# LoRA rows for each batch element: from masked sums on VectorE to an indirect DMA out of a DRAM table

## What was changed

The three adapters' stacked rows, with the bias parts now in each of them and already scaled, are written once to a DRAM table of 3 x 128 rows of 4 KB. VectorE computes a row number per partition and element (adapter times 128 plus partition), and copies the column of the next element to an integer tile. GpSimd issues an indirect DMA that brings those 128 rows into one of two `bsel` buffers. Element 0 keeps the masked sums. The other engines' order stays.

```diff
@@ build, memory @@
-        bsel = sb("bsel", [P, L], BF16)
+        bsel = sb("bsel", [P, 2, L], BF16)
...
+        row_f = sb("row_f", [P, N], F32)
+        spare = sb("spare", [P, 1], F32)
+        row_now = sb("row_now", [P, 2], U32)
@@ sync: bias rows, table @@
             for part in range(3):
-                dst = bst[BIAS_ROW + part:BIAS_ROW + part + 1, 0:L].rearrange("r (p i) -> r p i", p=P)
                 src = bscr_d[:, part, 6 * P:BCOLS].rearrange("(r p) i -> r p i", r=1)
-                sp.dma_start(dst, src).then_inc(s_bst, 16)
+                for a in range(ADAPTERS):
+                    dst = bst[BIAS_ROW + part:BIAS_ROW + part + 1, a * L:(a + 1) * L].rearrange("r (p i) -> r p i", p=P)
+                    sp.dma_start(dst, src).then_inc(s_bst, 16)
...
+            sp.wait_ge(row_ready, 1)
+            sp.dma_start(table_d.rearrange("(a p) s -> p a s", a=ADAPTERS),
+                         bst[:].rearrange("p (a s) -> p a s", a=ADAPTERS)).then_inc(s_table, 16)
             sp.wait_ge(wl_ready, UNITS)
@@ gpsimd @@
                 low_y(2, 0, g)
 
 
+            def gather_b(n, par):
+                pool.wait_ge(row_ready, n)
+                nc.gpsimd.tensor_tensor(spare[:], zero[:], zero[:], ALU.add)
+                nc.gpsimd.drain()
+                nc.gpsimd.indirect_dma_start(bsel[:, par], None, table_d,
+                                             bass.IndirectOffsetOnAxis(row_now[:, par:par + 1], 0)).then_inc(s_bsel, 16)
+
+            pool.wait_ge(s_table, 16)
+            gather_b(1, 1)
+
             def step(n, par, warm=False):
+                if warm or n < N - 1:
+                    pool.wait_ge(out_done, 4 * n)
+                    pool.wait_ge(s_bsel, 16 * n)
+                    gather_b(n + 1, 1 - par)
                 if warm or n < N - 2:
@@ vector @@
-            def select_b(n, adapters=range(ADAPTERS)):
+            def select_first_b():
 
                 bst3 = bst[:].rearrange("p (a s) -> p a s", a=ADAPTERS)
-                for a in adapters:
+                for a in range(ADAPTERS):
                     settle()
-                    m = b_mask[:, bass.ds(n, 1), a:a + 1].rearrange("p n a -> p (n a)")
+                    m = b_mask[:, 0:1, a:a + 1].rearrange("p n a -> p (n a)")
                     if a == 0:
-                        link(nc.vector.tensor_scalar(bsel[:], bst3[:, 0, :], m, None, ALU.mult))
+                        link(nc.vector.tensor_scalar(bsel[:, 0], bst3[:, 0, :], m, None, ALU.mult))
                         continue
-                    ins = nc.vector.scalar_tensor_tensor(bsel[:], bst3[:, a, :], m, bsel[:], ALU.mult, ALU.add)
+                    ins = nc.vector.scalar_tensor_tensor(bsel[:, 0], bst3[:, a, :], m, bsel[:, 0], ALU.mult, ALU.add)
                     if a < ADAPTERS - 1:
                         link(ins)
                     else:
-                        ins.then_inc(bsel_ready, 1)
+                        ins.then_inc(bsel_first, 1)
+
+            def next_row(n, par):
+                nc.vector.tensor_copy(row_now[:, par:par + 1], row_f[:, bass.ds(n, 1)]).then_inc(row_ready, 1)
 
...
+            link(nc.vector.scalar_tensor_tensor(row_f[:], lmask[:, 2, :], 2.0, lmask[:, 1, :], ALU.mult, ALU.add))
+            settle()
+            link(nc.vector.tensor_scalar(row_f[:], row_f[:], float(P), pack[:, IOTA_O:IOTA_O + 1], ALU.mult, ALU.add))
...
-                        dve.wait_ge(s_bst, 16 * (len(LORA_ROWS) * ADAPTERS + 3))
-                        select_b(0)
-                        dve.wait_ge(bsel_ready, 1)
+                        dve.wait_ge(s_bst, 16 * (len(LORA_ROWS) + 3) * ADAPTERS)
+                        select_first_b()
+                        dve.wait_ge(bsel_first, 1)
...
                 scale_bst(j)
+            settle()
+            next_row(1, 1)
...
-                select_b(n, [0] if first else range(ADAPTERS))
+                if more:
+                    next_row(n + 1, nxt)
                 if more:
                     low_x(n + 1, nxt, 1)
                     if first:
                         stack_t(n, par)
...
-                    if first:
-                        select_b(n, [1])
                     low_y(n + 1, nxt, 0, first)
...
-                    if first:
-                        select_b(n, [2])
                     low_y(n + 1, nxt, 1, first)
@@ tensor @@
-            def lora(n, chunks):
+            def lora(n, par, chunks):
 
                 pe.wait_ge(tt_ready, n + 1)
-                pe.wait_ge(bsel_ready, n + 1)
+                if isinstance(n, int) and n == 0:
+                    pe.wait_ge(bsel_first, 1)
+                else:
+                    pe.wait_ge(s_bsel, 16 * n)
                 for c in chunks:
-                    nc.tensor.matmul(out_ps[:, c, :], tt[:], bsel[:, c * CHUNK:(c + 1) * CHUNK], start=False,
+                    nc.tensor.matmul(out_ps[:, c, :], tt[:], bsel[:, par, c * CHUNK:(c + 1) * CHUNK], start=False,
                                      stop=True).then_inc(out_done, 1)
 
...
-                        lora(n, [0, 1])
-                lora(n, [2, 3])
+                        lora(n, par, [0, 1])
+                lora(n, par, [2, 3])
@@ host @@
-    nc = bacc.Bacc("TRN2", target_bir_lowering=False, num_devices=1)
+    nc = bacc.Bacc("TRN2", target_bir_lowering=False, num_devices=1, dynamic_dma_scratch_size=2048)
...
+    table = nc.dram_tensor("b_table_scratch", (ADAPTERS * P, L), BF16, kind="Internal").ap()
```

More of the change, by code:

```diff
@@ L28 @@
 I32 = mybir.dt.int32
+U32 = mybir.dt.uint32
 ALU = mybir.AluOpType
@@ L63 @@
 BIAS_ROW = 112
-STEP_LINKS = 32
+STEP_LINKS = 30
 BCOLS = P * 6 + L // P
@@ L77, with build @@
 BSEL_O = ROWSEL_O + 1
-PACK = BSEL_O + ADAPTERS
-def build(nc, xq_d, xr_d, wt_d, g_d, pack_d, la_d, lb_d, starts_d, bscr_d, out_d):
+IOTA_O = BSEL_O + ADAPTERS
+PACK = IOTA_O + 1
+def build(nc, xq_d, xr_d, wt_d, g_d, pack_d, la_d, lb_d, starts_d, bscr_d, table_d, out_d):
     from contextlib import ExitStack
@@ L145, in build @@
         b_part = bst[:, 2 * BCOLS:5 * BCOLS].rearrange("p (s c) -> p s c", s=3)
-        pack = bsel[:, 0:2 * PACK].bitcast(F32)
+        pack = bsel[:, 1, 0:2 * PACK].bitcast(F32)
         GX, AX_, XB = 0, 1, 8
@@ L206, in build @@
         tt_ready = sem("tt_ready")
-        bsel_ready = sem("bsel_ready")
+        bsel_first = sem("bsel_first")
+        table_ready = sem("table_ready")
+        s_table = sem("s_table")
+        row_ready = sem("row_ready")
+        s_bsel = sem("s_bsel")
         asel_ready = sem("asel_ready")
@@ L1035, in _ @@
             dense_first(2)
-            lora(0, [0, 1])
+            lora(0, 0, [0, 1])
             dense_first(3)
-            lora(0, [2, 3])
+            lora(0, 0, [2, 3])
             steps(pe, step)
@@ L1079 @@
     pack[BIAS_ROW:BIAS_ROW + 3, BSEL_O] = 1.0
+    pack[:, IOTA_O] = np.arange(P, dtype=f32)
     la = np.asarray(L0_ffn_lora_A).reshape(AR, KT // 2, 32, 2, POS).transpose(4, 2, 3, 1, 0).reshape(P, KT * AR)
@@ L1095 @@
     bscr = nc.dram_tensor("b_parts_scratch", (P, 3, BCOLS), BF16, kind="Internal").ap()
+    table = nc.dram_tensor("b_table_scratch", (ADAPTERS * P, L), BF16, kind="Internal").ap()
     out = nc.dram_tensor("out", (N, C, L), F32, kind="ExternalOutput").ap()
-    build(nc, *aps, bscr, out)
+    build(nc, *aps, bscr, table, out)
     r = run_bass_kernel_spmd(nc, [arrays], core_ids=[0])
```

## What the kernel has to compute

```python
def reference(x, c, conv_w, c_weight, conv_b, weight, bias, lora_A, lora_B, starts):
    # x [32, 128, 2048], weight [2048, 2048], lora_A [3, 16, 2048], lora_B [3, 2048, 16]
    y = conv1d(x, conv_w, padding=4, groups=4)                 # 9 taps
    y = y + (c @ c_weight.T)[:, :, None] + conv_b[None, :, None]
    seg = searchsorted(starts, arange(32), side='right') - 1
    idx = clip(seg - 1, 0, 2)
    lo = einsum('bsr,bor->bso', einsum('bsd,brd->bsr', y, lora_A[idx]), lora_B[idx])
    out = einsum('bsd,od->bso', y, weight) + bias
    out = out + where((seg > 0)[:, None, None], lo, 0)
    return x + out
```

## Baseline

| | |
|---|---|
| timed runs, median | 1629.33 us (1629.3 to 1629.76) |
| profiled execution, its time | 1630.3 us |
| its span | 1628.5 us |
| TensorE (PE) matmul busy | 1586.8 us (97%) |
| VectorE (DVE) busy | 1200.4 us (74%) |
| ScalarE (ACT) busy | 373.0 us (23%) |
| GpSimd (POOL) busy | 43.8 us (3%) |
| VectorE's 64 second and third masked sums | 150.5 us |

### Profiler output for the unedited kernel

How to read it: one execution, slowest core, us unless ns; L and a number is a source line. 1 busy time by engine, 2 the same in 40 slices (tenths; PEclk the granted TensorE clock), 3 DMA queues, 4 the chain that set the end, 5 groups by cost and what they waited for, 6 DMA issues and landing times.

```text
span 1628.5 us, 23420 instructions
## 1 busy us (share of the span) xinstructions
PE 1586.8 (97%) x8808; PEld 810.6 (50%) x8808; DVE 1200.4 (74%) x2101; ACT 373.0 (23%) x480; POOL 43.8 (3%) x86
## 2 busy tenths in 40 slices
PE   7499999999999999999999999999999999999998
PEld 5344455555555555555555555555555555555554
DVE  4689787777787777777777778777778777777761
ACT  2463222222122222122222212212212122212210
POOL 1211000000000000000000000000000000000000
PEclk9799999999999999999999999999999999999999
DMA  6831221112122112122111112111212211212211
GB/s 254 251 116 40 78 78 71 53 58 77 52 77 77 52 52 77 52 77 77 61 52 67 61 68 77 65 52 64 77 52 77 77 52 52 77 52 77 77 39 39
DMA packets 28101, 121.56 MB, mean 75 GB/s; under 512 B 3632, under 2 KB 5936, under 8 KB 22960
## 3 DMA queue, kind: packets, MB, share of 16 engines
q1 hardware_dynamic: 27504, 120.12, 20.9%
q10 hardware_dynamic: 576, 1.16, 0.2%
HBM read 87.11 MB, written 34.16 MB: 74 GB/s over the span
## 4 chain that ended last, share of the span: by engine, by line
PE 90%; DVE 4%; issue 3%; DMA 1%; ACT 1%; POOL 1%; ACTq 0%; DVEq 0%; POOLq 0%
PE out_ps L958 26%; PE out_ps L964 26%; PE out_ps L960 26%; PE conv_ps L938 9%; PE out_ps L993 2%; DVE wst L640 1%; DMA bst<-in_lb 1%; ACT wst L458 1%; DVE bsel L668 1%; PE conv_ps L927 1%; PE t_ps L951 0%; DVE amax L545 0%; DVE xsp L588 0%; PE t_ps L953 0%; DVE yy_mem L584 0%
## 5 line engine op out<-in xcount | busy, mean ns | idle before, releaser
L958 PE MATMUL out_ps<-wst,yt_mem 128*128 128x512 f16 x1984 | 590.4, 379 | 1.6 <-DVE yy_mem L656 1.6
L960 PE MATMUL out_ps<-wst,yt_mem 128*128 128x512 f16 x1984 | 590.2, 379 | 0.0
L964 PE MATMUL out_ps<-wst,yt_mem 128*128 128x512 f16 x1984 | 589.6, 378 | 0.0
L960 PEld LDWEIGHTS out_ps<-wst,yt_mem 128*128 128x128 f16 x1984 | 192.6, 97 | 236.4 <-issue 1.9
L964 PEld LDWEIGHTS out_ps<-wst,yt_mem 128*128 128x128 f16 x1984 | 158.7, 97 | 176.2 <-issue 1.1
L958 PEld LDWEIGHTS out_ps<-wst,yt_mem 128*128 128x128 f16 x1984 | 161.0, 97 | 156.5 <-issue 3.2
L604 DVE SCALAR_TENSOR_TENSOR yy_mem<-yy_mem,yb 128x256 f32<-128x256 f32 x240 | 105.4, 480 | 169.6 <-ACT yy_mem L413 169.6
L406 ACT ACTIVATE xsp<-yy_mem,scl 128x1024 f16<-128x1024 f32 x120 | 137.8, 1149 | 374.9 <-DVE yy_mem L584 374.9
L588 DVE SCALAR_TENSOR_TENSOR xsp<-yy_mem,scl,xsp 128x1024 f16<-128x1024 f32 x120 | 153.9, 1282 | 74.3 <-ACT xsp L406 74.3
L938 PE MATMUL conv_ps<-xsp,g_sp 128*128 128x256 f16 x1440 | 176.9, 272 | 5.1 <-DVE yy_mem L596 2.6
L413 ACT ACTIVATE yy_mem<-conv_ps,es 128x512 f32<-128x512 f32 x120 | 82.4, 687 | 420.5 <-PE conv_ps L938 419.1
(11 more groups left out here) (96 smaller groups left out, 813.9 us busy)
## 6 DMA issues: line engine op xcount, KB each, us to landing
xq<-in_xq SPq DMA_DIRECT2D x32, 1026.5 KB, 4.9
wst<-in_xr SPq DMA_DIRECT2D x62, 512.0 KB, 3.7
out<-wst SPq DMA_DIRECT2D x62, 512.0 KB, 2.6
wst<-in_wt SPq DMA_DIRECT2D x8, 2048.0 KB, 15.6
bst<-b_parts_scratch SPq DMA_DIRECT2D x18, 64.0 KB, 9.0
yy_mem<-in_xr SPq DMA_DIRECT2D x2, 512.0 KB, 4.5
out<-yy_mem SPq DMA_DIRECT2D x2, 512.0 KB, 2.6
xsp<-in_g SPq DMA_DIRECT2D x1, 768.0 KB, 5.2
```

Of the source, the lines that this page charges most:

```text
L958: nc.tensor.matmul(out_ps[:, c, :], yh, w_part(c, k, 0), start=(k == 0), stop=False)
L960: nc.tensor.matmul(out_ps[:, c, :], yh, w_part(c, k, 1), start=False, stop=False)
L964: nc.tensor.matmul(out_ps[:, c, :], yl, w_part(c, k, 0), start=False, stop=False)
```

## Timing with the edit

The edit cost 0.66% of the run time.

The kernel became slower: 1641.56 us median (1638.64 to 1641.87) against 1629.55 us in the same session, a ratio of 1.0066 on record with a 95% interval of 1.005 to 1.0082 (8 to 13 us; the two medians differ by 12.0 us). The profiled execution took 1641.61 us, its span 1639.8 us, 11.3 us more than before.

The account below looks back on a forecast made before the run. TensorE was taken to set the time from the second step on, so the first steps decide: 1629.3 + 4.9 (first gather) + 1 (second gather) = 1635 us, range 1631 to 1643 us; chance of slower 0.72.

Parts of the forecast that it names:

- The top of the range: GpSimd's gather issue costs as much as its library operation (6.22 us), twice: 1643 us.
- thirty steps give back nothing: From the second step on: TensorE sets the time, so removing masked sums of 0.74, 2.34 and 2.34 us gains nothing.
- the masked sums had held up the last convolution of step 1: Step 1: the 2.58 us wait and 1.7 us clock dip go; TensorE reaches the LoRA matmuls at about 170.7 us.
- the first gather makes TensorE wait: LoRA matmuls of step 1: rows there at about 178.2 us, step 2 begins at 182.1 us, 4.9 us late.
- the second gather, ahead of the maximum on GpSimd, adds about 1 us: GpSimd, ahead of the next maximum, which VectorE already awaits at 182 us: about 1 us added.
- The strongest way to not slower: First gather: issue well under 1 us, rows land in 2 us, clock hardly dips, gain pays the wait: 1630 us.

## Looking back

### Why the prediction was right in direction and half the size

The forecast was slower, 1635 us, with 1631 to 1643 us as its range; 1641.56 us lies within it near the top. The added time was put at 5.9 us (4.9 for a first wait and 1 for a second) and came out at 12.0 us. The top of the range stood for an issue as dear as GpSimd's library operation, twice, and that did not happen; that the time still lies inside is in part luck.

- **That thirty steps give back nothing, since VectorE's masked sums run there in its slack: right.** TensorE was busy for all of 400 to 800 us in both kernels with 2290 matmuls at the same clock, while VectorE fell from 302 to 258 us. VectorE's 159 us less of work over the kernel lay in its slack.
- **That the masked sums had held up the last convolution of step 1, so that TensorE would reach the LoRA matmuls some 4.4 us earlier: right, a little less.** The wait ahead of that convolution fell from 2.58 to 0.72 us and did not go whole, and the matmuls behind it ran at full clock; TensorE was at the LoRA matmuls 3.48 us earlier (171.59 instead of 175.07 us), and waited there.
- **That the first gather makes TensorE wait, since GpSimd issues it behind its four subtractions: right, and nearly to size.** TensorE waited 7.25 us for the gathered rows at the LoRA matmuls. The rows were forecast for 178.2 us and step 2 for 182.1 us; the LoRA matmuls started at 178.84 us and step 2 at 182.39 us. The issue and landing had been estimated at 6.0 us; 5.6 us passed from the last subtraction's end to the matmuls. That end came at 173.25 us and not at 172.2 us as forecast, and the dip of the clock behind the wait cost 1.39 us in place of 1.7. The profile's record of the gather, 1.29 us, ends before that: its bytes moved between 176 and 178 us, and over the 31 gathers 4.2 to 6.5 us (median 5.7) passed from issue to landing. The Trainium skill, page "Perfetto Trace Analysis", section "DMA Instruction — SWDGE (GPSIMD)", says that the record of such a DMA ends when the descriptors are written and not when the data has moved; the trace agrees, 0.95 to 2.1 us of record against 4.2 us to landing at the least. The Trainium skill, page "DMA: Bandwidth & Descriptors", section "Anatomy of one DMA — SWDGE (gpsimd) path", gives 2.0 us plus the bytes over 436 GB/s, which would be an estimate of 3.2 us for 512 KB; here no gather took less than 4.2 us, and the measurement decides.
- **That the second gather, ahead of the maximum on GpSimd, adds about 1 us: the step that failed.** It was put at 1 us without a working, and nothing was counted for the waits between. In fact GpSimd waited for the first gather to land (until about 178.8 us; the change has it wait for that semaphore), issued the second at 179.88 us, and then the profile shows 4.03 us of standing at the drain ahead of the maximum (put there so that the copied column is written before the maximum reads it), until about the time at which that gather landed, 184.9 us. With its own start-up of some 6 us behind that, the maximum over the partitions came at 190.95 us instead of 181.98. VectorE derives the scales from it and then the first convolution input of step 2, and TensorE waited 3.26 us for that, with 2.73 us of lower clock behind: 6.0 us in place of 1. With the drain of that one step replaced by a semaphore, the maximum came 2.2 us sooner behind the copy ahead of it, TensorE's wait fell to 0.89 us and the kernel took 1636.76 us. Some 1.5 us of the hold-up stayed, and what causes that is open.
- **The strongest way to not slower** was a gather so quick that the clock hardly dips. The gather was not quick; that way did not come about.

The main cause of the 12.0 us is thus the place of the first two gathers in GpSimd's order, and nothing that repeats: of the 11.3 us between the two profiled spans 11.29 are there at the second convolution group of step 2, and the 1428.4 us behind that are as long as before. With the first gather alone issued as soon as the table had landed, ahead of the four subtractions, the kernel took 1637.44 us; with only the second put behind the maximum, 1636.81 us; with both, 1628.76 us, where the kernel before took 1629.81 us. The single moves gain 4.1 and 4.8 us and the double one 12.8, since the waits overlap: with the first gather early, TensorE reached the convolution sooner and waited there 6.57 us instead of 3.26, so most of what the first move gave was lost again.

### What to carry to other kernels

Here work moved from a slack engine to a DMA, and the steady loop showed neither gain nor cost. In such a case look at the first iterations, where the queue order of the issuing engine decides what the new transfer stands behind and what then stands behind it. For an indirect DMA from GpSimd count issue to landing (here 5.7 us) and not the record's 1 to 2 us, and ask of every drain and cross-partition operation behind it whether it will wait for the data too. Issue such a gather as soon as its source exists, and put what others already wait for ahead of the next one.

### What the runs showed of the hardware

GpSimd's maximum over the partitions took 6.17 us to start with no gather in flight (both gathers moved), 9.13 to 11.35 us right behind a gather with a drain between, and 7.75 us without that drain. In the loop, where it comes some 30 us after a gather that takes 4.2 to 6.5 us to land, it took 6.0 to 6.3 us in the four uses between 229 and 382 us, so it is the gather in flight that matters and not that one had been there.

Whether TensorE's clock falls after a short wait differs between executions of nearly the same code. With both gathers moved, its first convolution in step 1 ran at full clock after 3.07 us of idling; with only the second moved, the clock fell to the lower level during the same convolution, after 3.06 us of idling, and the matmul pairs behind it took 1.06 instead of 0.59 us. The timelines of the two:

```profile
143.73 1.49 PE L977 MATMUL conv_ps<-xsp,g_sp 128*128 128x256 f16 x12 [3.07 <-DVE xsp L622]
```

```profile
144.44 2.24 PE L977 MATMUL conv_ps<-xsp,g_sp 128*128 128x256 f16 x12 [3.06 <-DVE xsp L622]
146.47 1.06 PE L997 MATMUL out_ps<-wst,yt_mem 128*128 128x512 f16 x2
```

The granted clock between 145 and 148 us was 1.00 in the first, which is 2.4 GHz, and 0.50 in the second, which is 1.2 GHz (the column behind GpSimd's busy time):

```profile
145.00:148.00 3.00, 3.00 (x16) 1.41 (x15) 1.76 (x6) 1.72 (x2) 0.00 (x0) 1.00 1.00 309
```

```profile
145.00:148.00 3.00, 3.00 (x13) 1.65 (x11) 1.80 (x5) 1.72 (x2) 0.00 (x0) 0.50 1.03 359
```

In the profiled executions of the three other kernels with gathers the clock fell too, after the same wait of 3.06 or 3.07 us. In the traces such a dip cost 1.2 to 2.9 us, which is of the order of the spread of the kernel with both moves (1627.64 to 1629.78 us); that it makes this spread is not shown.
